# Gates loaded into all partitions by DMA, products of ones between two stages, and another order of two steps on VectorE

## What was changed

The two gates, one number each, are read by DMA into all 128 partitions, and their two transfers are issued behind those of the gate weights and of b1 on ScalarE's queue. The product that spread them is gone, and the tanh reads the loaded tile. In place of ten transposes of the identity in float32 stand 22 products of the matrix of ones in bfloat16. In batch 0, VectorE weighs block 0 of the second expert before it chooses the next batch's experts.

```diff
-    WARM = (30, 10, 9, 5)
+    WARM = (30, 22, 9, 5)
...
-        gates_in = sb("gates_in", [1, 2])
+        gates_in = sb("gates_in", [P, 2])
...
                 else:
+                    weigh(b, 1, 0)
                     choose(b + 1)
-                    weigh(b, 1, 0)
                     fold(b)
...
-            sc.dma_start(gates_in[:, 0:1], g_xattn.rearrange("(o n) -> o n", o=1)).then_inc(gates_here, 16)
-            sc.dma_start(gates_in[:, 1:2], g_ffn.rearrange("(o n) -> o n", o=1)).then_inc(gates_here, 16)
             sc.dma_start(gw_rows[:, :], gate_w).then_inc(gw_here, 16)
             sc.dma_start(b1_rows[:, MA:MA + F2], b1).then_inc(gw_here, 16)
+            sc.dma_start(gates_in[:, 0:1], g_xattn.partition_broadcast(P)).then_inc(gates_here, 16)
+            sc.dma_start(gates_in[:, 1:2], g_ffn.partition_broadcast(P)).then_inc(gates_here, 16)
...
-            sc.wait_ge(tanh_in, 1)
-            sc.activation(tg[:, :], z_ps[:, 0:2], ACT.Tanh).then_inc(tg_done, 1)
+            sc.wait_ge(gates_here, 32)
+            sc.activation(tg[:, :], gates_in[:, :], ACT.Tanh).then_inc(tg_done, 1)
...
-            def spread_gates():
-                pe.wait_ge(gates_here, 32)
-                pe.matmul(z_ps[:, 0:2], ones[0:1, :], gates_in[0:1, :], start=True, stop=True).then_inc(tanh_in, 1)
...
-            spread_gates()
-            warm_up(WARM[1])
+            for _ in range(WARM[1]):
+                pe.matmul(o_ps[3][:, 0:P], ones_h[:, :], ones_h[:, :], start=True, stop=True)
```

More of the change, by code:

```diff
@@ L340, in flamingo_kernel @@
         first_rows_done, first_routed = sem("first_rows_done"), sem("first_routed")
-        routed, tanh_in, tg_done = sem("routed"), sem("tanh_in"), sem("tg_done")
+        routed, tg_done = sem("routed"), sem("tg_done")
         gwT_done, gwT_copied = sem("gwT_done"), sem("gwT_copied")
```

## The computation

```python
def xattn(h, ids, ctx):                       # ctx serves as Wg, Wu and Wd
    expert = minimum(clip(ids, 0, 24999) // 6250, 3)
    for e in range(4):
        g = silu(einsum('bsd,fd->bsf', h, ctx[e]))
        u = einsum('bsd,fd->bsf', h, ctx[e])
        y = einsum('bsf,df->bsd', g * u, ctx[e])
        out = where((expert == e)[..., None], y, out)
def ffn(h):
    probs = softmax(einsum('bd,ed->be', h.mean(axis=1), gate_W))
    vals, idx = top_k(probs, 2);  vals = vals / vals.sum(-1)
    a = gelu(einsum('bsd,bkdf->bksf', h, W1[idx]) + b1[idx])
    return einsum('bk,bksd->bsd', vals, einsum('bksf,bkfd->bksd', a, W2[idx]) + b2[idx])
x = x + tanh(g_xattn[0]) * xattn(layernorm(x), ids, ctx)
x = x + tanh(g_ffn[0]) * ffn(layernorm(x))
```

## The kernel as it stood

| | |
|---|---|
| median of 3 runs | 273.93 us (273.6 to 275.15) |
| profiled execution, its time and its span | 273.8 us, 271.9 us |
| TensorE busy | 265.9 us (98%) |
| VectorE busy | 211.4 us (78%) |
| ScalarE busy | 145.0 us (53%) |
| GpSimd busy | 117.7 us (43%) |
| TensorE's share of the chain that ended last | 91% |
| granted TensorE clock, every slice | 9 tenths or more |

### Profiler output for the unedited kernel

One profiled execution on the slowest core, in us unless ns is written; L12 is line 12 of the kernel. 1 busy time (PEld: TensorE's weight loads), 2 busy tenths in 40 slices (PEclk: granted clock), 3 DMA queues, 4 the chain that ended last, 5 costly groups with the idle time before them and its releaser, 6 DMA issues.

```text
span 271.9 us, 4389 instructions
## 1 busy us (share of the span) xinstructions
PE 265.9 (98%) x1320; PEld 219.0 (81%) x1320; DVE 211.4 (78%) x452; ACT 145.0 (53%) x210; POOL 117.7 (43%) x176
## 2 busy tenths in 40 slices
PE   8999999999999999999999999999999999999995
PEld 8888888887888888888888876788788877888783
DVE  8598978988888899687788676999498784868064
ACT  4662522286666777685358043789175953444120
POOL 6367058536666656344724013831267211910010
PEclk9999999999999999999999999999999999999999
DMA  6772024256654986531881543995399704940004
GB/s 197 274 213 95 2 77 156 77 123 169 140 116 117 270 190 93 146 77 42 267 257 77 166 147 86 336 244 174 101 295 218 216 0 118 322 163 0 0 0 154
DMA packets 45282, 40.24 MB, mean 148 GB/s; under 512 B 25256, under 2 KB 33710, under 8 KB 45260
## 3 DMA queue, kind: packets, MB, share of 16 engines
q1 hardware_dynamic: 42048, 29.83, 40.8%
q0 software_dynamic: 3040, 9.98, 12.6%
q10 hardware_dynamic: 172, 0.15, 0.2%
HBM read 25.52 MB, written 9.19 MB: 128 GB/s over the span
## 4 chain that ended last, share of the span: by engine, by line
PE 91%; DVE 4%; ACT 2%; POOL 1%; issue 0%; DVEq 0%; ACTq 0%
PE bank L1357 39%; PE bank L1331 12%; PE bank L1333 12%; PE bank L1332 12%; PE bank L1348 3%; PE bank L1409 2%; PE bank L1544 1%; PE bank L1545 1%; PE bank L1299 1%; PE bank L1339 1%; PE bank L1512 1%; DVE x_even L998 1%; PE bank L1295 1%; POOL expo L593 1%; PE bank L1511 1%; DVE ctx_lo L809 1%
## 5 line engine op out<-in xcount | busy, mean ns | idle before, releaser
L1331 PE MATMUL bank<-w_lo,ctx_hi 128*128 128x512 f32 x80 | 31.3, 392 | 0.0
L1333 PE MATMUL bank<-w_hi,ctx_lo 128*128 128x512 f32 x80 | 31.2, 390 | 0.0
L1332 PE MATMUL bank<-w_hi,ctx_hi 128*128 128x512 f32 x80 | 31.1, 389 | 0.0
L1212 ACT ACTIVATE act<-bank,tables 128x512 f32<-128x512 f32 x16 | 11.0, 687 | 32.9 <-PE bank L1333 32.1
L1088 ACT ACTIVATE aT_hi<-bank 128x512 fp32r<-128x512 f32 x18 | 10.8, 598 | 25.3 <-PE bank L1348 25.3
L537 POOL DMA_INDIRECT x_ring<-in_x,get_rows x17 | 17.0, 999 | 15.4 <-DVE put_rows L751 11.2
L1331 PE MATMUL bank<-ctx_lo,w_hi 128*128 128x512 f32 x60 | 23.6, 393 | 0.0
L549 POOL DMA_INDIRECT x_scratch<-x_ring,put_rows x17 | 21.4, 1262 | 4.8 <-POOL x_ring L548 4.6
L1357 PE MATMUL bank<-ctx_hi,hT_hi 128*128 (+1 forms) x80 | 23.4, 414 | 0.1
L1332 PE MATMUL bank<-ctx_hi,w_hi 128*128 128x512 f32 x60 | 23.4, 390 | 0.0
L1333 PE MATMUL bank<-ctx_hi,w_lo 128*128 128x512 f32 x60 | 23.4, 389 | 0.0
(11 more groups left out here) (236 smaller groups left out, 687.6 us busy)
## 6 DMA issues: line engine op xcount, KB each, us to landing
raw_ctx<-in_ctx SPq DMA_DIRECT2D x4, 1024.0 KB, 7.7
w_raw<-in_L_ffn_W SPq DMA_DIRECT2D x8, 512.0 KB, 4.8
x_even<-x_scratch SPq DMA_DIRECT2D x8, 257.0 KB, 4.4
w_raw<-in_L_ffn_W SPq DMA_DIRECT2D x8, 256.0 KB, 3.8
w_raw<-in_L_ffn_W SPq DMA_DIRECT2D x4, 448.0 KB, 3.7
out<-x_even SPq DMA_DIRECT2D x7, 256.0 KB, 2.4
w_raw<-in_L_ffn_W SPq DMA_DIRECT2D x4, 384.0 KB, 5.7
x_odd<-x_scratch SPq DMA_DIRECT2D x4, 257.0 KB, 3.5
```

Of the source, the lines that this page charges most:

```text
L1212: sc.activation(act[:, c % 2, :], hid_ps[k % 2][:, :], ACT.Gelu, bias=b1_of(s, c, slice(0, P), chosen[s])).then_inc(gelu_done, 1)
L1331: pe.matmul(dst, s_hi, m_lo, start=first, stop=False)
L1332: pe.matmul(dst, s_hi, m_hi, start=False, stop=False)
L1333: return pe.matmul(dst, s_lo, m_hi, start=False, stop=last)
```

## A guess before measuring

TensorE was taken to be on the path that ends last, at the start and in batch 0. 273.9 - 1.4 (start) - 0.9 (batch 0) = 271.6 us, range 270.2 to 273.4; 272.6 us if the clock rises as late as before.

## Timing with the edit

The edit cost 1.3% of the run time.

The change made the kernel slower: 277.38 us (median of 4 runs, 276.34 to 277.88) against 273.76 us (4 runs, 272.43 to 275.15), a ratio of 1.0127 with a 95% interval of 1.0068 to 1.0186. The profiled execution after took 276.34 us with a span of 274.4 us, 2.5 us more than the span before.

What follows compares the result with a forecast made beforehand.

Steps and rivals of the forecast that it cites:

- The sum: Whole kernel: 273.9 us less 1.4 us at the start and 0.9 us in batch 0 gives 271.6 us.
- the removal of the spreading product: Start, TensorE: the product that spread the gates goes, about 0.5 us; transposes come 0.3 to 0.5 us earlier.
- the way to the other side: Start: gates land beyond ScalarE's 1.56 us idle time or hold up the context's transfer; about 275.5 us; slower 0.07.
- the rival: Start: late gates let tanh and table load push ScalarE's first context part back some 3 us; about 275.5 us; slower 0.07.
- The clock would rise before the context's transposes: Start, TensorE: clock rises before the transposes, not after some twenty; twelve of them cost 1.3 us less.
- the weak stretch of the spreading product: Start, TensorE: without this stretch, products were expected to let the clock rise before the transposes.
- 1.4 us for the start: Start: total gain from earlier transposes and a faster clock, with ScalarE's splits at 0.60 us each limiting what is kept.
- 0.9 us in batch 0: Batch 0: weighing first fills VectorE's 1.33 us wait; TensorE's 0.93 us wait goes whole, the choice hardly later.

## Afterwards

### Why the prediction was wrong

The main cause of the slowdown: the broadcast gates landed at 9.2 us, and ScalarE's tanh and the table load behind it stand in its program ahead of the first context part, which the rest of the start depends on. That part started 2.6 us later (10.99 instead of 8.39 us), and TensorE idled 2.55 us for it. Moving only the tanh and the table load to later places, with the same late transfers, took the kernel from 277.38 to 272.81 us; the gates' part alone, put into the old kernel, took it from 273.98 to 278.66 us.

- *The sum had no term for the gates.* This is the step that failed. The prediction counted the removal of the spreading product as a gain, and put the landing of the broadcast gates at no cost. It named a late landing only as the way to the other side, at 275.5 us, and gave a slower kernel a chance of 0.07. It had no row that told when such a transfer lands, only that ScalarE had 1.56 us of idle time to spare, and the change put the two transfers behind two others. The second gate landed 7.1 us after its issue, and the rival happened nearly as described: ScalarE's first context part came 2.6 us later, against "some 3 us".
- *The rival's price left out the clock.* With the gates' part alone undone in the changed kernel (one partition, spread by a product), the kernel took 273.13 us. Against its profiled execution, the first expert product of the changed kernel came 5.06 us later (23.07 against 18.01). Of this 3.63 us had accumulated at ScalarE's first context part (10.99 against 7.36). From the four transposes that wait for this part to the next group of twelve, it took 4.57 us (11.64 to 16.21) against 3.14 us (8.01 to 11.15): the other 1.43 us went into running at the lower level, granted clock 0.50 from 12 to 15 us, after the idle time. By the Trainium skill, page "TensorE: Matmul & The Clock Gate", section "Part 1: The HAM clock gate", TensorE falls back to half its clock when it has been idle, and the trace agrees: idle from about 9.1 to 11.64 us, the granted clock 1.00 until 11 us and 0.50 from 12 us.
- *The clock would rise before the context's transposes.* It did in the profiled execution: twelve transposes in 1.53 us instead of 2.77 us. That the change brought this about is not shown. The reason given, that the weak stretch of the spreading product held the clock back, was not borne out: with the spreading product kept, the 22 products right behind it ran at 64 ns each, at the upper level. And the level also differed where TensorE's instructions did not. With the gates undone they are those of the kernel before up to 5.04 us; from there on TensorE ran at the upper level in the one execution (64 ns a product) and at the lower in the other (240 ns a transpose of the identity). With the gates' part alone in the old kernel, the level rose even within the first 30 products of ones, which took 3.19 us in place of 3.38 us. By the Trainium skill, page "TensorE: Matmul & The Clock Gate", section "Part 1: The HAM clock gate", the point of the rise differs between runs of one kernel. The trace agrees as far as it goes: the point differs here between executions in which TensorE had done the same up to there, but of each kernel there is only one profile. Why the profiled execution before stayed at the lower level until about 10.4 us, whether its transposes from 5.04 us on had a part in that, and how often the old kernel does so, is open. So the 1.3 us that the prediction booked for the clock may have come by luck and not by the change.
- *1.4 us for the start, had the gates been in time.* With the gates undone the first expert product started 2.0 us earlier than before in the profiled executions; but that execution took 270.88 us, 2.25 us less than the median of its kernel, so the 2.0 us are no measure of what the start gains in the median. The transposes were to come 0.3 to 0.5 us earlier; in the changed kernel they came 0.34 us later, as TensorE waited 1.59 us for the first context matrix, a wait that the sum left out.
- *0.9 us in batch 0.* TensorE's wait of 0.93 us for the last weighing went, as forecast, but not all of it was kept. From the transposes of the second batch's rows to VectorE's last additions it took 110.2 us before, and again 110.2 us with the gates' part alone; the four kernels with the new order took 109.6, 109.2, 109.8 and 109.5 us, so the order gives 0.4 to 1.0 us. The step left out is that TensorE reaches batch 1 earlier while the choice, and with it the weights that are loaded by it, comes no earlier. A new wait for the weighing arose there, of 0.66, 0.31, 0.88 and 0.55 us in these four, and the longer it was, the less was gained.
- *The whole without the gates.* The sum of 2.3 us compares with 0.5% of 273.98 us, about 1.4 us (0.4 to 2.3 us by the interval), measured with the gates undone.

Why the gates were so late is shown in part. Packets of the changed kernel by DMA queue, the first line from 4 to 5 us, the others from 5 to 6, 6 to 7, 7 to 8 and 8 to 9 us (q1 carries SyncE's transfers, here the context; q10 ScalarE's; packets, MB, and the time that the packets took, as a share of 16 engines):
```profile
q1 hardware_dynamic: 167, 0.34, 105.9%
...
q1 hardware_dynamic: 156, 0.30, 82.4%
q10 hardware_dynamic: 32, 0.00, 1.7%
...
q1 hardware_dynamic: 29, 0.05, 18.2%
q10 hardware_dynamic: 56, 0.00, 2.5%
...
q1 hardware_dynamic: 117, 0.24, 60.5%
q10 hardware_dynamic: 110, 0.00, 5.5%
...
q1 hardware_dynamic: 196, 0.40, 102.9%
q10 hardware_dynamic: 90, 0.00, 5.1%
```
Issued by 2.54 us, the gates' pieces moved from 5 us on and needed until 9.2 us; from 4 to 5 us not one of ScalarE's packets moved beside the context's 167. The moving itself is not what took so long: in these four microseconds ScalarE's packets took 1.7, 2.5, 5.5 and 5.1% of the engines' time, 0.15 us of all 16 in sum, and from 6 to 7 us both queues together kept the engines busy for only 20.7%. What held the pieces back, and the context's packets from 6 to 7 us, stays open.

The Trainium skill, page "DMA: Bandwidth & Descriptors", section "Queues, rings and completion order", says that a DMA engine takes turns between the queues that have work for it. From 8 to 9 us the trace agrees, with 90 of ScalarE's packets beside 196 of the context's; whether the engines already had the pieces as work from 4 to 5 us, no run here shows. The Trainium skill, page "DMA: Bandwidth & Descriptors", section "Specifications", sets 512 bytes as the least size for full rate, and the trace agrees: from 7 to 8 us one of ScalarE's packets, of four bytes each for the gates, took about 8 ns of an engine, one of the context's, of about 2 KB, about 83 ns, so the small ones moved at about a fiftieth of the rate.

### What to carry to other kernels

Before a load of one number is turned into a load into all partitions, price it as 128 transfers of a few bytes among whatever else moves at that time (behind two other transfers they landed 6.3 to 7.7 us after their issue here), and look for what stands behind its wait in the engine's program: here 1 KB held back the kernel's start by 3 us. If such a value is needed late, as these gates are, move its wait and its table load behind the urgent work; that alone, with everything else of the change kept, turned a loss of 1.3% into a gain of 0.4%. When an engine that is always busy is relieved of a wait, follow it to its next meeting with the other engines before the gain is counted.

### What the runs showed that was not expected

- With the two broadcast transfers issued first in ScalarE's queue, the second, 512 bytes to 128 partitions, still took 6.3 us to land (the first 2.8 us), and the context's first 1 MB was late beside them: TensorE began its transposes at 9.10 us instead of 6.5 to 7.6 us.
- The granted clock reads 1.00 in the first 10 us of the kernel before, although products and transposes there took about twice as long as later; after a fall in the middle of a run it reads 0.50. At the start of these kernels the durations tell the level, the column doesn't.
- In all six traces one weighing on VectorE coincides with GpSimd's CAST of 128 x 1536. It takes 1.01 to 1.76 us instead of 0.48 us and ends 0.28 or 0.29 us after the CAST's end (180.42 against 180.14 us before, 184.44 against 184.16 us after the change). Before the change TensorE did not wait for it; after, it did.
- The time from the start of VectorE's last additions to the end of the span was 5.3 us before, after, with the gates undone and with the tanh later, but 7.1 us with the gates' part alone and 7.3 us with the gates first. It lies behind the last product, so the two marks above leave it out. The last store, on ScalarE's queue, landed 3.9 and 4.0 us after its issue in these two executions and 2.0 to 2.1 us in the other four. Why is open. So some 1.8 us of these two profiled executions arose at the end and not at the start; whether the other runs of these two kernels have it is not shown.
